# Local attention: where the sum over the five neighbours is made, VectorE or GpSimd, in a conv, attention and expert kernel

## The chip, the cores and the metric

The kernel runs on one core of one Trainium2 chip, as a single launch. The metric is the device time of one execution in microseconds (us); the kernel before took 1706.36 us, the median of 3 runs from 1702.01 to 1708.77. The engines are called by their short names of the profile: PE (TensorE matmul), PEld (TensorE weight load), DVE (VectorE), ACT (ScalarE), POOL (GpSimd) and SP (SyncE, which issues most of the DMAs). The SBUF is the on-chip memory with 128 partitions; a PSUM bank holds 128x512 f32 results of TensorE.

## What is computed

Eight images of 128 channels and 32x32 pixels go through three layers: a conv attention over the 1024 pixels, an attention layer on tokens (a global attention of 8 heads beside a local one of 4 heads, a fusing MLP, two layer norms, an MLP), and a mixture of 8 experts with routing. The change is in the local attention alone:

```
kp, vp = pad k, v by 2 tokens on either side          # window of 5 neighbours
scores[s, h, w] = sum_d q[s, h, d] * kp[s + w, h, d] / sqrt(32)
attn = softmax over the 5 neighbours w (those outside masked)
o[s, h, d] = sum_w attn[s, h, w] * vp[s + w, h, d]    # <- this sum over w
x_local = o @ out_w.T + out_b
```

## The kernel before, in words

Tokens lie on partitions, 128 at a time, so that an image has 8 tiles of tokens. The local attention takes two tiles at a time: a group g, four groups for each of the 8 images (b), 32 groups in all. One group runs through these steps, all with tiles that exist once:

- `local_dot`: SP loads the keys and values of the window (`kv_win`, 1280 columns of k and v for each tile) and the queries (`ql_tok`) from DRAM, once the products of the group before are made (semaphore `lpv_made`); POOL multiplies queries and keys into `lprod` [128, 2, 5, 128] by two instructions of 640 columns (L1364), once the group before has been summed (`ol_made`).
- `local_max`: DVE sums over the 32 columns of a head (L2280), adds the mask, takes the maximum over the neighbours and subtracts it; ACT takes the exponential.
- `local_sum`: DVE sums and divides (L2296 to L2301); POOL multiplies the weights with the values, again into `lprod` (two instructions, L1371), and raises `lpv_made`.
- `local_out`: DVE sums `lprod` over the five neighbours by one TENSOR_REDUCE (L2308) of 1280 columns into 256, which reads with a stride of 128, and raises `ol_made`. For the first group of an image it also waits until TensorE has transposed the local result of the image before (`o_channels`), for `ol_tok` is one tile.

Around this, for each image: the maxima pass (L1578 on PE makes a 128x512 score tile, L2242 on DVE takes its maximum, `gmax`, 128 tiles), the scores pass (L1597 on PE, L1969 on ACT, the exponential), the product with the values (L1609), the conv attention of the next image (L1511 on PE and `cmax` L2175 on DVE, L1525, L1533) and the tail of the image before (`fuse1`, `ffn1` with the SiLU product `hid` L2313 on DVE, residuals, statistics, whose factors POOL works out in 11 small instructions, L1329 to L1339, the affine steps on POOL, the logits, ranks and `route`, eight indirect DMAs by POOL, L1407). Images 0 and 7 fill and empty this pipeline; the experts follow from 1540 us on.

The order of the steps in each engine's queue is fixed when the program is built. A planner lists every step with the engine, the us that it takes and the us until its result arrives (the table `PARTS`), packs them by list scheduling, and then moves single steps of single images by a few us, as a list says (`SHIFTS`, 47 entries: step, image, us). Each engine walks its own list; SP's list orders the DMA issues too. An engine takes its instructions strictly in order, and waits on semaphores.

Of the kernel before, what the change touches and what calls it, by code (L numbers as in the profile page):

```python
# [31 lines left out]
ALU = mybir.AluOpType  # L32
ACT = mybir.ActivationFunctionType
AX = mybir.AxisListType
# [16 lines left out]
WIN = 5  # L51
# [103 lines left out]
    "local_dot": [("sp", 0.9, 6.0), ("pool", 3.6, 0.2)],  # L155
    "local_max": [("dve", 2.1, 0.2), ("act", 0.25, 0.2)],
    "local_sum": [("dve", 0.7, 0.2), ("pool", 2.55, 0.2)],
    "local_out": [("dve", 2.3, 0.2)],
    "fuse1": [("pe", 1.73, 0.3), ("act", 1.2, 0.1), ("dve", 0.75, 0.2)],
    "ffn1": [("pe", 0.88, 0.3), ("act", 1.2, 0.1), ("dve", 0.75, 0.2)],  # L160
    "fuse2": [("pe", 1.74, 0.3), ("dve", 0.6, 0.1)],
# [47 lines left out]
ZERO_ROWS_FROM = 150.0  # L209
FIRST_WEIGHTS, WEIGHTS = 3, 20  # L210
SHIFTS = [
    ("norm_t2", 6, -3.0), ("fuse1", 6, -3.0), ("x1_channels", 3, -6.0), ("stats_u", 6, 3.0),
    ("conv_qk", 7, 3.0), ("ranks", 0, -6.0), ("stats_u", 6, -25.0), ("global_v", 2, 3.0),
    ("conv_guard", 2, -12.0), ("end_norm_v", 7, 25.0), ("local_sum", 7, 12.0), ("chain local", 0, 12.0),
    ("end_stats", 7, -25.0), ("norm_v", 5, 6.0), ("chain split", 3, 3.0), ("local_out", 0, 3.0),
    ("stats_t2", 5, -25.0), ("logits", 5, -3.0), ("stats_v", 3, -3.0), ("ranks", 2, -6.0),
    ("global_qk", 1, -3.0), ("pv_group", 6, -12.0), ("norm_t2", 2, -3.0), ("split", 1, 6.0),
    ("x_tokens", 2, -3.0), ("key_stacks", 3, -6.0), ("pv_group", 7, -12.0), ("conv_guard", 0, 3.0),
    ("fuse1", 6, 6.0), ("norm_t2", 2, 3.0), ("x_tokens", 1, 12.0), ("global_qk", 3, -12.0),
    ("a_channels", 3, -3.0), ("query_stacks", 2, -25.0), ("ffn2", 2, -3.0), ("split_low", 2, 12.0),  # L220
    ("chain split", 2, 12.0), ("chain queries", 6, -6.0), ("o_channels", 6, 3.0), ("guard", 1, 3.0),
    ("guard", 3, -6.0), ("split_low", 1, -6.0), ("query_stacks", 2, -6.0), ("fuse1", 6, -3.0),
    ("conv_pv", 2, -3.0), ("n2_channels", 6, 3.0), ("conv_max", 0, 3.0),
]

KEEP_OVER = 0.6
# [419 lines left out]
def hybrid_kernel(nc, x, wq, bq, wk, bk, wv, bv, g_in_w, g_in_b, g_out_w, g_out_b, t_in_w, t_in_b, t_out_w,  # L646
# [16 lines left out]
    with ctx:  # L663
        def sb(name, shape, dt=F32):
            return ctx.enter_context(nc.sbuf_tensor(name, shape, dt))

        def sem(name):
            return ctx.enter_context(nc.semaphore(name))
# [74 lines left out]
        lprod = sb("lprod", [P, 2, WIN, C])  # L743
# [3 lines left out]
        ol_tok = sb("ol_tok", [P, NT, C])  # L747
# [110 lines left out]
        lpv_made = sem("lpv_made")  # L858
        ol_made = sem("ol_made")
        tail_full = sem("tail_full")  # L860
# [60 lines left out]
        def after(eng, s, count):  # L921

            if not isinstance(count, int) or count > 0:
                eng.wait_ge(s, count)
# [63 lines left out]
        def tail_count(b, use):  # L988


            if use[0] == "global_v":
                return (0 if isinstance(b, int) and b == 0 else (b - 1) * (TAIL_TURNS + 2) + 2) + use[1]
            return b * (TAIL_TURNS + 2) + 4 + TAIL_TURN[use]
# [25 lines left out]
        def walk(name_, steps):  # L1019

            for b, (name, *args) in orders[name_]:
                steps[name](b, *args)
# [70 lines left out]
        def _(sp):  # L1093
# [85 lines left out]

            def local_dot(b, g):  # L1180
                if not (isinstance(b, int) and b == 0 and g == 0):
                    after(sp, lpv_made, b * 4 + g)
                for out_ in lqkv_out:
                    after(sp, out_, (b + 1) * HT * 32)
                after(sp, pads_zeroed, PAD_LOADS * 16)
                win = bass.AP(kv_d, (b * (N + 2 * PAD) + 2 * g * P) * 2 * C,
                              [[2 * C, P], [P * 2 * C, 2], [1, WIN * 2 * C]])
                sp.dma_start(kv_win[:, :, :, :].rearrange("p i w c -> p i (w c)"), win).then_inc(kv_in, 16)
                sp.dma_start(ql_tok[:, :, :],
                             ql_d[b, 2 * g * P:(2 * g + 2) * P, :].rearrange("(i p) c -> p i c", p=P))\  # L1190
                  .then_inc(kv_in, 16)
# [5 lines left out]
            def end_store(b, h):  # L1197
# [6 lines left out]
                          conv_guard=conv_guard, local_qkv=local_qkv, key_stacks=key_stacks, query_stacks=query_stacks,  # L1204
                          guard_rows=guard_rows,
                          local_dot=local_dot, store_t2=store_t2))


# [50 lines left out]
        def _(pool):  # L1259
# [52 lines left out]
            def wide(i, n=HT):  # L1312
                return (bc[:, i, :] if isinstance(i, int) else i)[:, None, :].to_broadcast([P, n, C])
# [54 lines left out]
            def local_sum(b, g):  # L1368
# [5 lines left out]
                        kv_win[:, i, :, C:2 * C].rearrange("p w (h d) -> p w h d", d=LD), ALU.mult)  # L1374
                m.then_inc(lpv_made, 1)

            def bias(b):
                after(pool, recalled, (b + 1) * 32)
                if b == 0:
                    pool.tensor_tensor(bc[:, BC["gn_b"], :], bc[:, BC["gn_b"], :], bc[:, BC["ffn_b2"], :], ALU.add)\  # L1380
                        .then_inc(rows_summed, 1)
                pool.tensor_tensor(a_old[:, :, :], a_old[:, :, :], wide(BC["fus_b2"], NT), ALU.add)\
                    .then_inc(bias_added, 1)
                pool.tensor_tensor(t_old[:, :, :], t_old[:, :, :], wide(fnb_bc[:, :], NT), ALU.add).then_inc(t_bias, 1)
# [39 lines left out]
            def end_route(b, h, n):  # L1424
# [4 lines left out]
                                        rows[:, i, :], None, bounds_check=last_slot, oob_is_err=False)\  # L1429
                    .then_inc(rows_out, 16)  # L1430

            walk("pool", dict(end_stats=end_stats, end_affine_u=end_affine_u, end_route=end_route, stats_t=stats_t, local_dot=local_dot, local_sum=local_sum, bias=bias, stats_u=stats_u,
                            affine_u=affine_u, stats_v=stats_v, norm_v=norm_v, stats_t2=stats_t2, route=route))


# [10 lines left out]
        def _(pe):  # L1446
# [6 lines left out]
            def transpose_weight(i):  # L1453
                if i >= MAX_BANKS:
                    pe.wait_ge(weights_used, i - MAX_BANKS + 1)
                _, _, r = NAT[i]
                turn(max_ps[i % MAX_BANKS][:, 0:r], nat[0:r, i * C:(i + 1) * C], r).then_inc(weights_filled, 1)
# [639 lines left out]
        def _(dve):  # L2097
            v = nc.vector

            def copy_weight(i):  # L2100
                name, _, r = NAT[i]
                dve.wait_ge(weights_filled, i + 1)
                ps = max_ps[i % MAX_BANKS]
                if name == "cqk":
                    v.memset(cqkT[:, :], 0.0).then_inc(const_dve, 1)
                    dve.wait_ge(const_dve, 1)
                    v.tensor_copy(cqkT[:, :].rearrange("p (z s d) -> p z s d", z=2, d=D)[:, :, 0:3, :],
                                  ps[:, 0:2 * D].rearrange("p (z s d) -> p z s d", z=2, s=1).to_broadcast([P, 2, 3, D]))\
                        .then_inc(weights_used, 1)
                elif name == "g0":  # L2110
                    v.tensor_scalar(TARGET[name], ps[:, 0:r], 0.25, None, ALU.mult).then_inc(weights_used, 1)
                else:
                    v.tensor_copy(TARGET[name], ps[:, 0:r]).then_inc(weights_used, 1)
# [187 lines left out]
                v.tensor_tensor(ls[:, :, :, :], ls[:, :, :, :], lsum[:, :, None, :].to_broadcast([P, 2, WIN, LH]),  # L2301
                                ALU.mult).then_inc(local_step, 1)

            def local_out(b, g):
                after(dve, lpv_made, b * 4 + g + 1)
                if g == 0 and not (isinstance(b, int) and b == 0):
                    after(dve, tail_full, tail_count(b - 1, ("o_channels", 1, 1)) + 1)
                v.tensor_reduce(ol_tok[:, 2 * g:2 * g + 2, :],  # L2308
                                lprod[:, :, :, :].rearrange("p i w c -> p i c w"), AX.X, ALU.add).then_inc(ol_made, 1)

            def silu(b, use, m, h):
                tail_done(dve, b, use)
                v.scalar_tensor_tensor(hid[:, m, h * HN:(h + 1) * HN], tanh_t[:, :], 1.0, half_t[:, :],  # L2313
                                       ALU.add, ALU.mult).then_inc(hid_made, 1)
# [213 lines left out]
            def end_ranks(b, h):  # L2528
# [7 lines left out]
                for i in range(HT):  # L2536
# [14 lines left out]
                           end_stats=end_stats, end_centre=end_centre, end_ffn1=end_ffn1, end_ffn2=end_ffn2, end_norm_v=end_norm_v, end_norm_t2=end_norm_t2,  # L2551
                           end_logits=end_logits, end_ranks=end_ranks, weight=weight, fold=fold, conv_qk=conv_qk, global_qk=global_qk, split_low=split_low, conv_v=conv_v, conv_max=conv_max, conv_guard=conv_guard, conv_pv=conv_pv,
                           stats_t=stats_t, local_qkv=local_qkv, global_v=global_v,
                           max_tile=max_tile, guard=guard, guard_rows=guard_rows, o_tokens=o_tokens, local_max=local_max,
                           local_sum=local_sum, local_out=local_out, fuse1=fuse1, ffn1=ffn1, fuse2=fuse2,
                           ffn2=ffn2, stats_u=stats_u, stats_v=stats_v, 
                           stats_t2=stats_t2, logits=logits, ranks=ranks))

# [104 lines left out]
```

## Time and profile before

| | |
|---|---|
| median of 3 runs | 1706.36 us (1702.01 to 1708.77) |
| the profiled execution | 1706.53 us, of which the span of the trace is 1704.4 us |
| mean granted TensorE clock | 0.956 |
| PE busy, share of the span | 1555.7 us, 91% |
| DVE busy | 1376.1 us, 81% |
| ACT busy | 1005.2 us, 59% |
| POOL busy | 632.1 us, 37% |

The span runs from the first instruction to the last. Matmul ends are modelled in the profile, so that a PE that is shown busy may still have waited a little before a matmul; the waits of the weight loads (PEld) show this better. A group of instructions is shown with its count, its total and mean time, and the idle time of its engine just before it with whoever ended that.

### The profile page before, as it was taken

Reading aid. Unit: us, or ns where it says so; the run is one execution under the profiler, and the core shown is the slowest. Engines: PE = TensorE matmul, PEld = TensorE weight load, DVE = VectorE, ACT = ScalarE, POOL = GpSimd, SP = SyncE. Lnnn points to the kernel's source line nnn. Section 1 sums busy time; section 2 is a strip of 40 time slices with the busy share of each in tenths; the row PEclk is TensorE's granted clock in tenths of the full one; section 3 lists DMA queues with packets and bytes.
Section 4 is the critical chain, followed back from the end, with each engine's and each line's share of the span. In section 5 each row is a group of like instructions: output and inputs, shape, how many; then the busy total and the mean of one; then the engine's idle time right before and its main releaser. Section 6 shows DMA issues by size and latency. Waiting matters only on the chain.

```text
span 1704.4 us, 24899 instructions
## 1 busy us (share of the span) xinstructions
PE 1555.7 (91%) x8479; PEld 783.9 (46%) x8479; DVE 1376.1 (81%) x2823; ACT 1005.2 (59%) x1907; POOL 632.1 (37%) x1030
## 2 busy tenths in 40 slices
PE   6778999999999999999999999999989998879993
PEld 4524334443454345434543454435532332449992
DVE  4378997789888998999798978998988882637984
ACT  2302756666766676767676766766676577315443
POOL 4201301104641454145414542544444156224562
PEclk8866999999999999999999999999999998989996
DMA  2254731144214421432143203521152111033335
GB/s 73 89 155 139 261 97 44 35 121 124 81 48 125 120 81 48 139 107 81 48 147 99 81 25 107 141 90 57 69 150 95 45 69 46 7 88 105 109 118 213
DMA packets 122899, 165.38 MB, mean 97 GB/s; under 512 B 14135, under 2 KB 86892, under 8 KB 122773
## 3 DMA queue, kind: packets, MB, share of 16 engines
q1 hardware_dynamic: 115284, 153.60, 30.0%
q0 software_dynamic: 4608, 7.30, 1.3%
q10 hardware_dynamic: 2880, 2.88, 0.5%
q8 instruction: 68, 1.11, 0.3%
q14 instruction: 59, 0.48, 0.1%
HBM read 104.41 MB, written 61.15 MB: 97 GB/s over the span
## 4 chain that ended last, share of the span: by engine, by line
PE 56%; DVE 24%; ACT 6%; issue 5%; POOL 4%; DMA 4%; SPq 1%; POOLq 0%; ACTq 0%; DVEq 0%
PE bank L1609 9%; PE bank L1578 8%; DVE gmax L2242 8%; PE bank L1597 7%; PE bank L1533 7%; PE bank L1843 4%; DVE cmax L2175 3%; PE bank L1450 3%; PE bank L1525 3%; PE bank L1646 2%; DMA kv_d<-lqkv 2%; PE bank L1636 2%; DVE ol_tok L2308 2%; ACT prob L1969 2%; PE bank L1547 1%
## 5 line engine op out<-in xcount | busy, mean ns | idle before, releaser
L1969 ACT ACTIVATE prob<-bank 128x512 f32<-128x512 f32 x1024 | 572.4, 596 | 275.9 <-PE bank L1597 273.3
L2242 DVE TENSOR_REDUCE gmax<-bank 128x1 f32<-128x512 f32 x1024 | 657.6, 680 | 44.4 <-PE bank L1578 42.8
L1578 PE MATMUL bank<-k_stack,q_stack 96*128 96x512 bf16 x1024 | 395.4, 394 | 32.5 <-DVE gmax L2242 18.9
L1597 PE MATMUL bank<-q_stack,k_stack 99*128 99x512 bf16 x1024 | 388.9, 387 | 23.7 <-ACT prob L1969 18.5
L1609 PE MATMUL bank<-prob,v_tok 128*32 128x512 f32 x2048 | 279.1, 618 | 0.9 <-ACT prob L1969 0.9
L1578 PEld LDWEIGHTS bank<-k_stack,q_stack 96*128 96x128 bf16 x1024 | 99.9, 99 | 263.9 <-DVE gmax L2242 160.3
L1364 POOL TENSOR_TENSOR lprod<-ql_tok,kv_win 128x640 f32<-128x640 f32 x64 | 100.5, 1591 | 317.1 <-DMA ql_tok<-ql_d 269.3
L1597 PEld LDWEIGHTS bank<-q_stack,k_stack 99*128 99x128 bf16 x1024 | 99.4, 98 | 194.7 <-ACT prob L1969 129.3
L1371 POOL TENSOR_TENSOR lprod<-ls,kv_win 128x640 f32<-128x640 f32 x64 | 81.4, 1294 | 281.2 <-DVE ls L2301 281.1
L1533 PEld LDWEIGHTS bank<-cv_tok,cprob 128*128 128x128 f32 x960 | 114.9, 193 | 25.9 <-DVE t_tok L2209 13.0
L1533 PE MATMUL bank<-cv_tok,cprob 128*128 128x129 f32 x960 | 122.3, 280 | 1.9 <-DVE t_tok L2209 1.1
L1440 POOL DMA_INDIRECT y_d<-kv_win,token_e x80 | 82.6, 1033 | 75.8 <-DVE kv_win L2607 56.0
L1918 ACT ACTIVATE cprob<-bank 128x512 f32<-128x512 f32 x120 | 70.8, 599 | 37.1 <-PE bank L1525 33.5
L2175 DVE TENSOR_REDUCE cmax<-bank 128x1 f32<-128x512 f32 x128 | 86.7, 684 | 5.9 <-PE bank L1511 4.8
L1407 POOL DMA_INDIRECT rows_d<-rows,slot x56 | 55.3, 987 | 96.0 <-DVE slot L2407 81.0
L1609 PEld LDWEIGHTS bank<-prob,v_tok 128*32 128x32 f32 x2048 | 40.6, 109 | 97.4 <-issue 63.0
L1329 POOL TENSOR_TENSOR mv<-stats 128x4 f32<-128x4 f32 x58 | 11.9, 205 | 183.4 <-DVE stats L2214 183.4
L2308 DVE TENSOR_REDUCE ol_tok<-lprod 128x256 f32<-128x1280 f32 x32 | 76.3, 2385 | 1.6 <-PE bank L1450 1.6
L1511 PE MATMUL bank<-ck_stack,cq_stack 128*128 128x512 f32 x128 | 69.4, 544 | 8.6 <-DVE cmax L2175 6.3
L1525 PE MATMUL bank<-cq_stack,ck_stack 128*128 128x512 f32 x128 | 69.6, 568 | 4.1 <-ACT cprob L1918 3.1
L1995 ACT ACTIVATE tanh_t<-bank,hcols 128x512 f32<-128x512 f32 x56 | 38.5, 687 | 44.8 <-PE bank L1636 29.8
L1338 POOL TENSOR_TENSOR rstd<-mv,half_pow 128x4 f32<-128x4 f32 x58 | 58.9, 1015 | 4.6
(290 smaller groups left out, 2462.8 us busy)
## 6 DMA issues: line engine op xcount, KB each, us to landing
kv_win<-kv_d SPq DMA_DIRECT2D x32, 1280.0 KB, 5.5
kv_d<-lqkv SPq DMA_DIRECT2D x64, 128.0 KB, 2.3
gparts_d<-cprob SPq DMA_DIRECT2D x24, 256.0 KB
gparts_d<-parts SPq DMA_DIRECT2D x24, 256.0 KB
q_stack<-gparts_d SPq DMA_DIRECT2D x32, 192.0 KB, 3.2
k_stack<-gparts_d SPq DMA_DIRECT2D x16, 384.0 KB, 5.1
rows_d<-rows SPq DMA_DIRECT2D x10, 528.0 KB, 6.3
cprob<-rows_d SPq DMA_DIRECT2D x8, 660.0 KB, 5.4
```

The lines of the kernel that those rows point to most:

```text
L1364: m = pool.tensor_tensor(lprod[:, i, :, :], ql_tok[:, i, None, :].to_broadcast([P, WIN, C]), kv_win[:, i, :, 0:C], ALU.mult)
L1371: m = pool.tensor_tensor(lprod[:, i, :, :].rearrange("p w (h d) -> p w h d", d=LD), ls[:, i, :, :, None].to_broadcast([P, WIN, LH, LD]), k ...
L1440: pool.indirect_dma_start(y_d, bass.IndirectOffsetOnAxis(ap=token_e[e % 2][:, i:i + 1], axis=0), y_e[e % 2][:, i, :], None, bounds_check=l ...
L1525: mm(ps[:, :], ck_stack[:, j * P:(j + 1) * P], cq_stack[:, h * HN:(h + 1) * HN], start=True, stop=True).then_inc(full, 1)
L1533: last = mm(ps[:, 0:C + 1], conv_prob(b, i // HT)[:, j, (i % HT) * P:(i % HT + 1) * P], cv_tok[:, j, :], start=(j == 0), stop=(j == NT - 1))
L1578: mm(max_ps[max_bank(n)][:, :], q_stack[quad][0:KROWS, h, i * P:(i + 1) * P], key_slot(b, quad)[0:KROWS, h, j * HN:(j + 1) * HN], start=Tr ...
L1597: mm(score_ps[n % 2][:, :], key_slot(b, quad)[0:KM, h, j * P:(j + 1) * P], q_stack[quad][0:KM, h, half * HN:(half + 1) * HN], start=True, ...
L1609: last = mm(o_ps[CG * h:CG * (h + 1), :], v_tok[:, j, quad * QH + h, :], prob[:, g % 2, h, :], start=(j == 0), stop=(j == NT - 1))
L1969: nc.scalar.activation(prob[:, g % 2, h, :], score_ps[n % 2][:, :], ACT.Exp).then_inc(exp_made, 1)
L2175: v.tensor_reduce(cmax[:, t // 2, t % 2:t % 2 + 1], ps[:, :], AX.X, ALU.max)\
L2242: v.tensor_reduce(gmax[:, h, i, j:j + 1], max_ps[max_bank(n)][:, :], AX.X, ALU.max)\
L2308: v.tensor_reduce(ol_tok[:, 2 * g:2 * g + 2, :], lprod[:, :, :, :].rearrange("p i w c -> p i c w"), AX.X, ALU.add).then_inc(ol_made, 1)
```

## The change

The sum over the neighbours leaves DVE. POOL makes it right behind its own products, by three additions of contiguous stretches: neighbours 0 and 1 plus 2 and 3 (two stretches of 256 columns, 512 in all), then 0 plus 1 (256 columns), then plus neighbour 4 (256 columns) into `ol_tok`. Each addition waits on a semaphore for the one before, `lpv_made` now counts three per group, and SP's wait for the products is renumbered so that it still ends after the product. The wait for the transposes of the image before (`o_channels`) moves with the last addition into POOL's queue. The planner's entry for the step is now POOL's, 2.8 us instead of 2.3, and the list of moved steps is another one (49 entries), so that the queues of all engines can have another order.

```diff
-    "local_out": [("dve", 2.3, 0.2)],
+    "local_out": [("pool", 2.8, 0.2)],
...
 SHIFTS = [
-    ("norm_t2", 6, -3.0), ("fuse1", 6, -3.0), ("x1_channels", 3, -6.0), ("stats_u", 6, 3.0),
...
+    ("o_tokens", 3, -6.0), ("bias", 3, -6.0), ("guard_rows", 2, -12.0), ("local_out", 0, 25.0),
+    ("ranks", 5, 3.0), ("chain split", 2, -12.0), ("affine_u", 5, -25.0), ("fuse2", 6, -12.0),
...
@@ SP: local_dot
-                    after(sp, lpv_made, b * 4 + g)
+                    after(sp, lpv_made, (b * 4 + g - 1) * 3 + 1)
@@ POOL
+            def local_out(b, g):
+                n = (b * 4 + g) * 3
+                after(pool, lpv_made, n + 1)
+                pool.tensor_tensor(lprod[:, :, 0:2, :], lprod[:, :, 0:2, :], lprod[:, :, 2:4, :], ALU.add)\
+                    .then_inc(lpv_made, 1)
+                after(pool, lpv_made, n + 2)
+                pool.tensor_tensor(lprod[:, :, 0, :], lprod[:, :, 0, :], lprod[:, :, 1, :], ALU.add)\
+                    .then_inc(lpv_made, 1)
+                after(pool, lpv_made, n + 3)
+                if g == 0 and not (isinstance(b, int) and b == 0):
+                    after(pool, tail_full, tail_count(b - 1, ("o_channels", 1, 1)) + 1)
+                pool.tensor_tensor(ol_tok[:, 2 * g:2 * g + 2, :], lprod[:, :, 0, :], lprod[:, :, WIN - 1, :], ALU.add)\
+                    .then_inc(ol_made, 1)
@@ DVE
-            def local_out(b, g):
-                after(dve, lpv_made, b * 4 + g + 1)
-                if g == 0 and not (isinstance(b, int) and b == 0):
-                    after(dve, tail_full, tail_count(b - 1, ("o_channels", 1, 1)) + 1)
-                v.tensor_reduce(ol_tok[:, 2 * g:2 * g + 2, :],
-                                lprod[:, :, :, :].rearrange("p i w c -> p i c w"), AX.X, ALU.add).then_inc(ol_made, 1)
```

## Rows read from the trace of the kernel before

**Rows 1.** The page: busy us and share of each engine.

```profile
PE 1555.7 (91%) x8479; PEld 783.9 (46%) x8479; DVE 1376.1 (81%) x2823; ACT 1005.2 (59%) x1907; POOL 632.1 (37%) x1030
```

**Rows 2.** Busy us by stretch, with PEclk, DMA share and GB/s.

```profile
530.00:620.00 90.00, 84.85 (x438) 36.45 (x438) 84.72 (x155) 58.80 (x114) 36.30 (x61) 1.00 0.41 112
620.00:710.00 90.00, 89.22 (x531) 46.35 (x530) 77.93 (x170) 63.32 (x124) 33.21 (x63) 1.00 0.32 93
350.00:1430.00 1080.00, 1029.72 (x5616) 464.19 (x5616) 936.99 (x1886) 736.05 (x1428) 446.13 (x796) 0.99 0.31 92
```

**Rows 3.** Waits: who waited for whom, us, times, longest.

```profile
PEld bank L1578 <- DVE gmax L2242: 160.3, 285, 2.7
PEld bank L1597 <- ACT prob L1969: 129.3, 285, 1.5
PEld bank L1511 <- DVE cmax L2175: 52.6, 94, 2.6
POOL lprod L1364 <- DVE ol_tok L2308: 47.8, 4, 25.5
```

**Rows 4.** The chain that ended last, by engine.

```profile
PE 56%; DVE 24%; ACT 6%; issue 5%; POOL 4%; DMA 4%; SPq 1%; POOLq 0%; ACTq 0%; DVEq 0%
```

**Rows 5.** The chain's pieces that are the sum: start, us, what.

```profile
175.27 2.30 DVE ol_tok L2308
...
1105.86 0.57 DVE ol_tok L2308
...
1233.48 1.92 DVE ol_tok L2308
```

**Rows 6.** Groups by line: count, busy us, mean ns, idle before and releaser.

```profile
L2308 DVE TENSOR_REDUCE ol_tok<-lprod 128x256 f32<-128x1280 f32 x32 | 76.3, 2385 | 1.6 <-PE bank L1450 1.6
L2600 DVE TENSOR_TENSOR kv_win<-kv_win,prob_e 128x512 f32<-128x512 f32 x16 | 11.1, 692 | 0.5
L1364 POOL TENSOR_TENSOR lprod<-ql_tok,kv_win 128x640 f32<-128x640 f32 x64 | 100.5, 1591 | 317.1 <-DMA ql_tok<-ql_d 269.3 <-DVE ol_tok L2308 47.8
L1371 POOL TENSOR_TENSOR lprod<-ls,kv_win 128x640 f32<-128x640 f32 x64 | 81.4, 1294 | 281.2 <-DVE ls L2301 281.1
L1393 POOL TENSOR_TENSOR a_old<-a_old,bc 128x512 f32<-128x512 f32 x14 | 19.9, 1421 | 1.1
L1401 POOL TENSOR_TENSOR x<-x,t_old 128x512 f32<-128x512 f32 x14 | 17.8, 1270 | 1.1
L1335 POOL TENSOR_TENSOR mv<-mv 128x4 f32<-128x4 f32 x58 | 11.5, 199 | 4.6
L1380 POOL TENSOR_TENSOR bc<-bc 128x128 f32<-128x128 f32 x1 | 0.5, 454 | 10.5 <-DMA a_old<-kept_d 10.5
```

**Rows 7.** The timeline around one sum: weight loads and DVE.

```profile
581.60 2.37 DVE L2308 TENSOR_REDUCE ol_tok<-lprod 128x256 f32<-128x1280 f32 x1
...
584.62 0.19 PEld L1511 LDWEIGHTS bank<-ck_stack,cq_stack 128*128 128x128 f32 x1 [1.12 <-DVE cmax L2175]
...
585.91 0.19 PEld L1511 LDWEIGHTS bank<-ck_stack,cq_stack 128*128 128x128 f32 x1 [0.44 <-DVE cmax L2175]
```

**Rows 8.** The SiLU product: ns min/median/max, first and last start.

```profile
L2313 DVE SCALAR_TENSOR_TENSOR hid<-tanh_t,half_t x56: 668/692/2029, 369.8 to 1396.4; 128x512 f32<-128x512 f32 x56
```

**Rows 9.** The timeline where one such product meets POOL's.

```profile
531.00 3.49 POOL L1364 TENSOR_TENSOR lprod<-ql_tok,kv_win 128x640 f32<-128x640 f32 x2 [25.50 <-DVE ol_tok L2308]
531.38 1.72 DVE L2313 SCALAR_TENSOR_TENSOR hid<-tanh_t,half_t 128x512 f32<-128x512 f32 x1
```

**Rows 10.** Groups by line of 350 to 1430 us: SiLU product and sum.

```profile
L2308 DVE TENSOR_REDUCE ol_tok<-lprod 128x256 f32<-128x1280 f32 x27 | 64.5, 2388 | 1.6 <-PE bank L1450 1.6
L2313 DVE SCALAR_TENSOR_TENSOR hid<-tanh_t,half_t 128x512 f32<-128x512 f32 x56 | 49.9, 891 | 9.7 <-ACT half_t L1873 9.4
```

**Rows 11.** The timeline of POOL at the last image's last group.

```profile
1427.40 2.49 POOL L1371 TENSOR_TENSOR lprod<-ls,kv_win 128x640 f32<-128x640 f32 x2 [3.90 <-DVE ls L2301]
...
1436.05 1.08 POOL L1407 DMA_INDIRECT rows_d<-rows,slot  x1 [6.17 <-DVE slot L2407]
```

More of the change, by code:

```diff
@@ L211 @@
 SHIFTS = [
-    ("norm_t2", 6, -3.0), ("fuse1", 6, -3.0), ("x1_channels", 3, -6.0), ("stats_u", 6, 3.0),
[L213 to L223, printed above, removed]
+    ("o_tokens", 3, -6.0), ("bias", 3, -6.0), ("guard_rows", 2, -12.0), ("local_out", 0, 25.0),
+    ("ranks", 5, 3.0), ("chain split", 2, -12.0), ("affine_u", 5, -25.0), ("fuse2", 6, -12.0),
+    ("split", 4, -25.0), ("norm_v", 1, -25.0), ("local_out", 2, 12.0), ("local_dot", 1, 3.0),
+    ("fuse2", 6, -12.0), ("fuse1", 6, -25.0), ("stats_t2", 3, 3.0), ("query_stacks", 0, -25.0),
+    ("stats_v", 3, 3.0), ("o_channels", 6, -6.0), ("conv_pv", 1, 3.0), ("pv_group", 7, -25.0),
+    ("conv_qk", 2, 3.0), ("norm_u", 6, 6.0), ("split_low", 1, 3.0), ("chain split", 5, 25.0),
+    ("norm_v", 6, -12.0), ("split", 3, 25.0), ("global_qk", 1, -6.0), ("local_dot", 7, -12.0),
+    ("norm_t2", 6, -3.0), ("local_out", 3, -12.0), ("chain split", 4, -25.0), ("norm_t2", 2, -25.0),
+    ("local_sum", 3, -3.0), ("norm_t2", 2, -12.0), ("end_ranks", 7, 25.0), ("conv_max", 0, 3.0),
+    ("stats_v", 1, -25.0), ("a_channels", 4, -3.0), ("chain end0", 7, -3.0), ("o_tokens", 3, 6.0),
+    ("split", 4, -3.0), ("logits", 2, -25.0), ("conv_qk", 2, -3.0), ("ranks", 2, 3.0),
+    ("end_fuse1", 7, -25.0), ("norm_t", 5, -25.0), ("norm_u", 4, 3.0), ("logits", 5, 3.0),
+    ("norm_t", 4, -3.0),
 ]
@@ L1430, in end_route @@
                     .then_inc(rows_out, 16)
-            walk("pool", dict(end_stats=end_stats, end_affine_u=end_affine_u, end_route=end_route, stats_t=stats_t, local_dot=local_dot, local_sum=local_sum, bias=bias, stats_u=stats_u,
+            walk("pool", dict(end_stats=end_stats, end_affine_u=end_affine_u, end_route=end_route, stats_t=stats_t, local_dot=local_dot, local_sum=local_sum, local_out=local_out, bias=bias, stats_u=stats_u,
                             affine_u=affine_u, stats_v=stats_v, norm_v=norm_v, stats_t2=stats_t2, route=route))
@@ L2554, in _ @@
                            max_tile=max_tile, guard=guard, guard_rows=guard_rows, o_tokens=o_tokens, local_max=local_max,
-                           local_sum=local_sum, local_out=local_out, fuse1=fuse1, ffn1=ffn1, fuse2=fuse2,
+                           local_sum=local_sum, fuse1=fuse1, ffn1=ffn1, fuse2=fuse2,
                            ffn2=ffn2, stats_u=stats_u, stats_v=stats_v,
```

## The prediction

> **What bounds the kernel now.** I read the page first, for the load of each engine [rows 1]. PE is shown busy for 91% of the span, DVE for 81%, POOL for 37%. The reader is to see two engines near full and one with room, which is the one that takes the work.
>
> Then the busy times by stretch [rows 2]. From 350 to 1430 us the pipeline is full, with one image each 180 us or so. There DVE is busy for 936.99 of 1080 us (87%) and POOL for 446.13 (41%). Inside one image the two halves differ: from 530 to 620 us DVE is at 94% (84.72 of 90) and PE at 84.85, from 620 to 710 us PE is at 89.22 of 90 and DVE at 77.93. So DVE paces the first half, in which the maxima, the conv maxima, the local attention and the tail meet, and PE the second.
>
> The waits show it from PE's side [rows 3]: weight loads waited 160.3 us for `gmax` and 52.6 us for `cmax`, both DVE's, and 129.3 us for ACT. Part of each wait lies under a matmul that still runs, so 213 us is not a loss, but DVE makes TensorE wait more than ACT does.
>
> Last the chain of waits: PE has 56% of it, DVE 24%, POOL 4% [rows 4]. The sum stands on it 13 times: from 175.27 us to 1233.48, eleven pieces of 2.28 to 2.41 us and two shorter ones (0.57 and 1.92), 28.0 us together; four of the eleven lie between 528 and 606 us, three between 723 and 777 us [rows 5]. So the sum is at times what everything waits for, though it has 32 instances and only 13 count.
>
> **What is removed.** 32 reductions of 2385 ns, 76.3 us of DVE [rows 6], 64.5 us of it between 350 and 1430 us, 27 instances [rows 10]. DVE's load there falls from 937.0 to 872.5 us, 87% to 81%. What that is worth has three readings.
> - By the chain: 28.0 us, if nothing else is just as late.
> - From below: at 581.60 us a sum takes 2.37 us, and the next load that depended on DVE waited 1.12 us, where the same load waited 0.44 us shortly after [rows 7]. So PE lost about 0.6 us more by this sum, for it had other tiles to work on. 13 times 0.6 is 8 us.
> - From above: if DVE's fill of 87% were what the schedule can reach, the 1080 us would shrink with DVE's load, by 64.5 / 937 x 1080 = 74 us.
>
> I take three quarters of the chain's figure, 21 us. The stretches in which the sums stand on the chain are those where DVE is at 94%, where later work moves up by nearly the whole instruction; the quarter is lost where PE or ACT is close behind.
>
> **What is added.** 96 additions on POOL. The one of 512 columns I take from L1401, two SBUF operands and no broadcast: 1270 ns [rows 6]. For 256 columns no row exists; between 454 ns at 128 columns (L1380) and 1270 ns at 512 a column costs (1270 - 454) / 384 = 2.1 ns, so 454 + 128 x 2.1 = 726 ns. A group costs 1270 + 2 x 726 = 2722 ns, and two handovers of 4.6 / 58 = 0.08 us each (L1335 waits for the instruction before it), 2.9 us in all. From below, L1371 makes 640 columns in 1294 ns, 2.0 ns each, 1024 columns in 2.1 us; from above, L1393 at 1421 ns for 512 gives 3.1 us. 32 groups are 87 us of POOL, 74 us of them (27 groups) from 350 to 1430 us: POOL goes from 41% to 48% there. It hides in POOL's idle time: POOL waited 281.1 us before L1371 for DVE's weights alone [rows 6]. From product to `ol_tok` takes 2.9 us and no longer queues behind DVE; in the last image the product ended at 1429.9 us, and POOL then idled for 6.17 us before `route` [rows 11], so the additions fit there too.
>
> The 47.8 us in which POOL waited for the sum before `local_dot` [rows 3] also go. They were idle time of an engine with room; I count nothing for them. The first group of an image still can't be summed before `o_channels` of the image before; that wait now stands in POOL's queue, and what is behind it is the next `local_dot` and the statistics of the tail. The statistics need `o_channels` too, and `local_dot` had to wait for the sum before, so I price it at nothing.
>
> **Contention.** The product `hid` reads two SBUF tiles and takes 692 ns at the median, but up to 2029 [rows 8], and its slow cases lie beside POOL's products: at 531 us one takes 1.72 us, and POOL's pair 3.49 us [rows 9]. The mean of the 56 is 891 ns [rows 10], 199 over the median, 11.1 us in all. 74 us more of POOL are 17% more chances if every one of its 446 us counts [rows 2], 1.9 us of DVE; if only the products do, 54 of 64 of (100.5 + 81.4) us [rows 6], 153 us, they are 48% more, 5.3 us. I take 3 us, half of it on the chain; with POOL's own delay 2 us, with 0 and 5 as bounds.
>
> The Trainium skill speaks against the change here. "SBUF — State Buffer", section "Who interferes with whom", says that a VectorE instruction with two SBUF inputs contends with a GpSimd instruction that reads SBUF, each shutting the other out for its whole length, and that `tensor_reduce` never contends on this chip. The trace agrees with the first part, 668 against 2029 ns [rows 8]. By that rule the old sum disturbed nobody and the new ones disturb `hid`; the sum above already has it. "GPSIMD Engine Reference", section 4.1, sends elementwise work and sums along a row to VectorE, GpSimd being about two times slower. The trace agrees in kind: 512 columns take 692 ns on DVE (L2600) and 1270 on POOL (L1401), 1.8 times [rows 6]. But the strided reduction takes 2385 ns against 2.7 us, so this step gets only 14% longer on the emptier engine.
>
> **The new order.** All queues may differ, DMA issues too. The trace can't show it. What an order can win or lose is the chain's time that is neither PE nor DVE: ACT 6, issue 5, POOL 4 and DMA 4% [rows 4], 19% of 1704, 324 us. A change of 4% of that, 13 us, either way is my bound, and 0 the value, being a guess between the two.
>
> **The sum.** -21 + 2 + 0 = -19 us on the profiled execution's 1706.5 us, 1687.5; that execution is within 0.2 us of the median, so I predict 1687 us.
>
> **Rivals.**
> - *PE and ACT stand right behind DVE.* PE is shown busy for 1029.72 of 1080 us [rows 2] and its waits for ACT are 129.3 us [rows 3]. Then each sum gives back 0.6 us: -8 + 2 = -6, 1700 us. For it speaks the share of PE on the chain, against it the 94% of DVE. Chance 0.20.
> - *DVE paces more than the chain shows.* The chain is one path of many; 19 sums not on it may have delayed a near one. Half the upper reading, 37 us, gives 1670 us. For it speak the 213 us of loads that waited for DVE. Chance 0.24.
> - *POOL's queue becomes the wait: slower.* The sum stands ahead of a tail's statistics, whose 11 steps and power cannot start until it is done, 2.9 us each time, and their result releases ACT and PE. POOL has 4% of the chain now, 68 us. If 14 of the 27 sums stood so, 41 us would be lost against 19 won, 1728 us; it decides from 19 / 2.9 = 7 such sums on. Against it: POOL idles over half of the time. A milder form, 10 sums, gives 1717. Chance 0.11.
>
> My forecast has 0.45 (1675 to 1697). A difference that this kernel's measurement can tell from none is about 0.5%, 8.5 us: 1697.8 to 1714.9 is "same". Faster is 0.45 + 0.24 = 0.69, same 0.20, slower 0.11. The range reaches down to 28 + 13 us of gain less contention, 1667, and up to the first rival with a poor order, 1700 + 10 = 1710.
>
> **What the profile after would show.** No reduction of `lprod` into `ol_tok` on DVE, its busy time down by 70 to 75 us; three POOL groups, of 1.27, 0.7 and 0.7 us; POOL busy near 720 us; the mean of `hid` at 0.92 to 0.97 us; loads' waits for `gmax` and `cmax` below 213 us by some 15 to 40; the chain's share of DVE below 24%, of POOL not above 6%. The forecast is wrong if POOL's additions or statistics appear on the chain with over 30 us more, if the waits for `gmax` stay and merely move to ACT, or if a DMA such as the window's load arrives later.

## The result, and the profile after

The changed kernel takes 1698.39 us (median of 20 runs), before 1706.36 us (20 runs). The ratio is 0.9957, 95% interval 0.9945 to 0.9969: 7.3 us or 0.43% faster, under the 0.5% that I had set as the bound of a difference. I had forecast 1687 us, 19 us faster. The interval excludes both no change and my forecast. (One of the 20 runs took 2942 us; it is left out of the ratio.)

All profiled times of the changed kernel are of one execution, 1701.38 us with a span of 1699.6. The page after, in the parts that answer to [rows 1] and [rows 4], busy times first and then the chain by engine:

```profile
PE 1550.0 (91%) x8475; PEld 784.8 (46%) x8475; DVE 1310.6 (77%) x2791; ACT 1004.8 (59%) x1907; POOL 721.2 (42%) x1126
...
PE 63%; DVE 18%; ACT 6%; DMA 5%; issue 4%; POOL 3%; SPq 1%; POOLq 0%; ACTq 0%; DVEq 0%
```

DVE lost 65.5 us (1376.1 to 1310.6) and POOL gained 89.1 (632.1 to 721.2). DVE's share of the chain fell from 24 to 18%, some 100 us, and PE's rose from 56 to 63%, about as much. The chain went over to TensorE, and hardly became shorter.

The busy times by stretch, beside [rows 2]:

```profile
530.00:620.00 90.00, 87.11 (x469) 40.65 (x469) 77.49 (x157) 60.04 (x117) 40.98 (x77) 1.00 0.39 114
620.00:710.00 90.00, 89.03 (x512) 42.85 (x511) 76.27 (x167) 65.85 (x126) 40.36 (x60) 1.00 0.28 89
350.00:1430.00 1080.00, 1029.60 (x5617) 467.03 (x5616) 881.92 (x1879) 738.07 (x1431) 524.12 (x878) 0.98 0.30 92
```

In the stretch that DVE had filled to 94% it is at 86% now (77.49 of 90). TensorE has 469 matmuls in it against 438, but over the 1080 us 5617 against 5616: what it gained in this half of the image it did not keep.

The waits of the weight loads, beside [rows 3], and POOL's wait in its new step:

```profile
PEld bank L1593 <- DVE gmax L2257: 145.0, 248, 5.0
...
PEld bank L1612 <- ACT prob L1984: 117.0, 251, 2.7
...
POOL ol_tok L1389 <- PE bank L1465: 102.5, 6, 27.4
...
PEld bank L1526 <- DVE cmax L2190: 52.4, 96, 1.1
```

The loads' waits for `gmax` fell by 15 us, those for `cmax` not at all (52.6 to 52.4). The third row is the wait for `o_channels`, which now stands in POOL's queue: six times, 102.5 us. It cost nothing that could be measured: `moved_last_add` below has the same wait (113.7 us) and is level with a kernel whose sum is not on POOL. The new instructions themselves, and the product `hid`, min/median/max in ns:

```profile
L1381 POOL TENSOR_TENSOR lprod<-lprod x32: 1263/1272/2143, 148.2 to 1422.2; 128x512 f32<-128x512 f32 x32
L1384 POOL TENSOR_TENSOR lprod<-lprod x32: 721/726/1199, 149.5 to 1423.6; 128x256 f32<-128x256 f32 x32
L1389 POOL TENSOR_TENSOR ol_tok<-lprod x32: 721/725/1059, 150.3 to 1424.4; 128x256 f32<-128x256 f32 x32
...
L2321 DVE SCALAR_TENSOR_TENSOR hid<-tanh_t,half_t x56: 675/692/2023, 359.8 to 1386.6; 128x512 f32<-128x512 f32 x56
```

The additions take what I had worked out: 1272, 726 and 725 ns at the median against 1270, 726 and 726. What an addition costs on its engine was not the mistake.

### The profile page after: what moved, and what is told of

Read it like the earlier page. It is cut to its first block, busy times and chain, and to the rows that moved or that the text cites. A ratio compares the mean times of both kernels' runs of the same rounds, so it can differ in the third digit from the quotient of the medians.

```text
span 1699.6 us, 24956 instructions
## 1 busy us (share of the span) xinstructions
PE 1550.0 (91%) x8475; PEld 784.8 (46%) x8475; DVE 1310.6 (77%) x2791; ACT 1004.8 (59%) x1907; POOL 721.2 (42%) x1126
## 4 chain that ended last, share of the span: by engine, by line
PE 63%; DVE 18%; ACT 6%; DMA 5%; issue 4%; POOL 3%; SPq 1%; POOLq 0%; ACTq 0%; DVEq 0%
PE bank L1624 11%; PE bank L1593 9%; PE bank L1612 9%; PE bank L1548 7%; DVE gmax L2257 6%; PE bank L1858 4%; PE bank L1465 4%; DVE cmax L2190 3%; PE bank L1540 2%; PE bank L1651 2%; PE bank L1661 2%; ACT prob L1984 2%; DMA kv_d<-lqkv 2%; PE bank L1567 1%; PE bank L1562 1%
## 5 line engine op out<-in xcount | busy, mean ns | idle before, releaser
L1612 PE MATMUL bank<-q_stack,k_stack 99*128 99x512 bf16 x1024 | 393.9, 391 | 23.9 <-ACT prob L1984 16.9
L1612 PEld LDWEIGHTS bank<-q_stack,k_stack 99*128 99x128 bf16 x1024 | 100.0, 99 | 191.2 <-ACT prob L1984 117.0
L1389 POOL TENSOR_TENSOR ol_tok<-lprod 128x256 f32<-128x256 f32 x32 | 24.2, 756 | 104.5 <-PE bank L1465 102.5
L2241 DVE TENSOR_TENSOR lqkv<-bank,bc 128x384 f32<-128x384 f32 x64 | 35.4, 553 | 35.4 <-DMA kv_d<-lqkv 24.5
```

The costliest lines, as they stand in the source:

```text
L1612: mm(score_ps[n % 2][:, :], key_slot(b, quad)[0:KM, h, j * P:(j + 1) * P], q_stack[quad][0:KM, h, half * HN:(half + 1) * HN], start=True, ...
```

## The experiments

Every run is compared with runs of the kernel before on the same chip; a gain or loss in us is the ratio's distance from 1 times 1706. "Old queues" are those of the kernel before, "new queues" those of the changed one.

### The sum alone and the plan alone

The kernel `moved_only` has the old plan, with the sum handed to GpSimd at its planned time. The kernel `plan_only` has the new plan, with the reduction handed back to VectorE.

```diff
+            if step[1][0] == "local_out":
+                engine = "pool"       # moved_only; plan_only: "dve"
```

> Queues of the kernel before, planned with its own costs and list of moves; only the sum itself is made by GpSimd, at the place in GpSimd's queue that its planned time gives. Theory A (TensorE and ScalarE stand right behind VectorE, so 76 us off VectorE is worth little): 0.3 to 0.7% faster than before, 1695 to 1701 us, like the changed kernel. Theory B (the sum is worth its 19 to 28 us and the new order took most of it back): 1.1 to 1.6% faster, 1679 to 1687 us. Theory C (GpSimd's additions delay a chain of their own, and the new order is what wins): same or slower than before, 1706 us or more.

Measured: ratio 1.0026 (1.0010 to 1.0041), 4 us slower than before. The move without its plan is no gain at all. Of the three theories only C allowed this time.

> Queues of the changed kernel, planned with its costs and its list of moves, but the sum is VectorE's one reduction again, at its planned time. Theory A: the new order alone is neutral and VectorE's load costs 5 to 10 us against the changed kernel, so 1703 to 1709 us. Theory B: slower than before by 12 to 20 us, 1718 to 1726 us. Theory C: faster than the changed kernel, under 1698 us.

Measured: 1.0162 (1.0140 to 1.0185), 28 us slower than before and 35 us slower than the changed kernel. None of the three ranges held it. So the new order took nothing back from the sum; with the sum on DVE it loses.

### Relief and load of VectorE in the old queues

One kernel copies one neighbour in place of the sum (`one_neighbour_dve`), the other makes the sum twice (`twice_dve`).

```diff
-                v.tensor_reduce(ol_tok[:, 2 * g:2 * g + 2, :],
-                                lprod[:, :, :, :].rearrange("p i w c -> p i c w"), AX.X, ALU.add).then_inc(ol_made, 1)
+                v.tensor_copy(ol_tok[:, 2 * g:2 * g + 2, :], lprod[:, :, 0, :]).then_inc(ol_made, 1)   # one_neighbour_dve
...
+                v.tensor_reduce(... the same ...).then_inc(again, 1)       # twice_dve: ahead of the reduction
+                after(dve, again, b * 4 + g + 1)
```

> The kernel before, with the sum left out: VectorE only copies the product of one neighbour (256 columns) into the result, so the other four are not in it. It takes some 2 us from VectorE for each of 32 groups and adds nothing to GpSimd: the ceiling of what relief of VectorE is worth with the old queues. Theory A: 0.3 to 0.8% faster, 1693 to 1701 us. Theory B: 1.2 to 1.8% faster, 1676 to 1686 us. If it is far faster than the kernel with the sum on GpSimd in the old queues, what GpSimd adds is the cost.

Measured: 0.9981 (0.9967 to 0.9995), 3 us faster (1 to 6 by the interval), at the slow edge of theory A and far from B. It is not the whole sum that left DVE: the 32 copies still take 12.9 us. The page says that DVE was relieved of 60 us, and what became of the chain:

```profile
PE 1550.0 (91%) x8479; PEld 784.6 (46%) x8479; DVE 1316.5 (78%) x2823; ACT 1005.0 (59%) x1907; POOL 632.1 (37%) x1030
...
PE 64%; DVE 16%; ACT 7%; issue 5%; POOL 5%; DMA 2%; SPq 1%; POOLq 0%; ACTq 0%; DVEq 0%
```

PE's share is 64% here, 8 points up, DVE's 8 points down. The 28.0 us of [rows 5] were gone, and the kernel was 3 us shorter: another way through the program, by TensorE's queue, was as long within 3 us. In the timeline around the place of [rows 7], it is now DVE that waits for TensorE:

```profile
580.87 0.69 DVE L2175 TENSOR_REDUCE cmax<-bank 128x1 f32<-128x512 f32 x1 [0.51 <-PE bank L1511]
```

> The kernel before with the reduction made twice on VectorE, 76 us more of its time and one short wait for each. If VectorE paced the kernel (87% busy, at 94% in the first half of an image), 76 us more cost 30 to 60 us, 2 to 3.5% slower. If TensorE stood right beside it on both sides (theory A), the cost is near what relief gives, 5 to 15 us; a cost far above the gain would say that the old load is just at the knee, where VectorE begins to be the pace.

Measured: 1.0529 (1.0505 to 1.0552), 90 us slower for 76 us of extra reductions, above the 30 to 60 us that I had expected if VectorE paces the kernel. DVE's share of its chain is 30%:

```profile
PE 54%; DVE 30%; issue 6%; ACT 5%; POOL 3%; DMA 2%; SPq 0%; POOLq 0%; ACTq 0%; DVEq 0%
```

Here the load did set the time. The busy times of 350 to 1430 us are:

```profile
350.00:1430.00 1080.00, 997.18 (x5274) 453.28 (x5273) 953.40 (x1816) 681.61 (x1315) 400.69 (x710) 0.96 0.29 88
```

DVE is shown busy for 88% of the stretch (953.40 of 1080), against 87% before [rows 2]: the time grew until the doubled sums fitted in at nearly the same fill, and 76.3 / 0.87 = 88 us. The two sums stand on the chain for 106.9 us, the one before for 28.0. So 60 us less give 3, and 76 us more cost 90: the old queues stood near a knee. Where exactly between the two loads it lies was not tried. Some of the 90 us may be the lower clock (0.96 here, 0.99 before; see the last section), and each sum made twice also holds the group's next step back by 2.4 us: POOL's wait for it rose from 47.8 to 73.9 us. Neither was tried apart.

### What else stands in the way

TensorE was relieved by making the maxima products for half of the keys, which VectorE reads twice, so that its own time stays: in the old queues PE's busy time fell from 1555.7 to 1484.0 us, DVE's from 1376.1 to 1372.8.

```diff
-                mm(max_ps[max_bank(n)][:, :], q_stack[...], key_slot(b, quad)[0:KROWS, h, j * HN:(j + 1) * HN], ...)
+                mm(max_ps[max_bank(n)][:, 0:HN // 2], q_stack[...], key_slot(b, quad)[0:KROWS, h, j * HN:j * HN + HN // 2], ...)
...
-                v.tensor_reduce(gmax[:, h, i, j:j + 1], max_ps[max_bank(n)][:, :], AX.X, ALU.max)
+                v.tensor_reduce(gmax[:, h, i, j:j + 1], max_ps[max_bank(n)][:, None, 0:HN // 2].to_broadcast([P, 2, HN // 2]), AX.XY, ALU.max)
```

> The kernel before, with TensorE relieved instead of VectorE: each of the 1024 maxima products is made for 256 keys only, and VectorE reads these 256 columns twice, so that its reduction keeps 512 columns. The guard of the softmax is then the maximum over half of the keys. It takes 1024 x 0.11 = 110 us of streaming from TensorE, 80 us of it between 350 and 1430 us. If VectorE and TensorE stand side by side in the queues of before (theory A), it gives little, as the relief of VectorE did: under 15 us. If TensorE alone is the wall, 40 us or more.

Measured: 0.9919 (0.9887 to 0.9951), 14 us faster, at the edge of what I had called little.

> The same edit in the changed kernel, in which VectorE already has 60 us less to do. Theory A, both engines side by side: now that both are relieved it gives clearly more than in the kernel before, 20 to 60 us below the changed kernel's 1698. If it gives no more than there, the wall in the changed kernel is neither engine's load but the order of the queues or ScalarE.

Measured: 0.9854 (0.9811 to 0.9896) against before, 25 us; that is 18 us below the changed kernel by the ratios. This is at the lower edge of theory A's range, and not clearly apart from the 14 us in the old queues.

Both reliefs in the old queues:

> The kernel before, with both reliefs: VectorE copies one neighbour in place of the sum, which alone gave 3 us, and the maxima products are made for half of the keys, which alone gave 14 us. If the two engines stand side by side, each hiding the other's relief, the two together give clearly more than 17 us: 30 us or more. If the order of the queues and the latencies between engines are the wall, they add up, 15 to 20 us.

Measured: 0.9861 (0.9838 to 0.9885), 24 us. The single gains add up to 17, with some 6 us of uncertainty, so that the 7 us between are not clear of the noise. If the two engines hide any relief of each other, it is less than theory A wanted.

Then ScalarE, by the exponential of half of each score tile, and all three together:

```diff
-                nc.scalar.activation(prob[:, g % 2, h, :], score_ps[n % 2][:, :], ACT.Exp)
+                nc.scalar.activation(prob[:, g % 2, h, 0:HN // 2], score_ps[n % 2][:, 0:HN // 2], ACT.Exp)
...
-                prob[:, g % 2, h, :],                                       # read by the product with the values
+                prob[:, g % 2, h, None, 0:HN // 2].to_broadcast([P, 2, HN // 2]),
```

> The kernel before with ScalarE relieved: the exponential is taken of the first 256 of the 512 queries of each score tile only, and the product with the values reads these twice, so that TensorE streams as many columns as before. 1024 x about 0.25 us, some 250 us, leave ScalarE. If ScalarE's throughput stands beside the others, it gives as much as TensorE's relief did (14 us) or more; if it was the short path of the fixed order (the exponential's latency between two TensorE steps that share two banks), also. Under 5 us if ScalarE matters to nothing while VectorE and TensorE are as they are.

Measured: 0.9938 (0.9916 to 0.9959), 11 us, between the two bounds; ACT's busy time fell by 190.5 us (1005.2 to 814.7), not 250.

> The three reliefs together in the old queues: one neighbour copied, half of the maxima products, half of the exponentials. If each engine hides the others' relief, it is far below the kernel with the first two (1683 us): 1600 to 1650 us. If the fixed order with its latencies is the wall, the reliefs only add: 1655 to 1680 us.

Measured: 0.9742 (0.9726 to 0.9758), 44 us; the three single gains add up to 28. The page of it shows what a kernel looks like from which 64 us of VectorE, 87 of TensorE and 200 of ScalarE were taken:

```profile
PE 1468.8 (89%) x8479; PEld 779.6 (47%) x8479; DVE 1312.4 (79%) x2823; ACT 805.2 (49%) x1907; POOL 630.5 (38%) x1030
...
PE 47%; DVE 28%; POOL 9%; issue 6%; ACT 5%; DMA 3%; SPq 1%; POOLq 0%; ACTq 0%; DVEq 0%
```

It is 44 us shorter, and PE is still shown busy for 89%. At 1660.93 us it lies where I had expected it if the fixed order is the wall, and yet the gains did more than add up: 44 against 28, clear of the noise, so the engines hide some of each other's relief. Most of what was taken from them turned into idle time. That the order of the queues, planned for the old durations, holds the rest is my inference from this; what speaks for it is that the same relief gives 37 us in another order, as shown below.

### What the additions cost GpSimd

In the old queues the moved sum is slower than no sum on DVE by 0.45% (1.0026 against 0.9981), 8 us. First the place: ten of the 24 sums of groups 1 to 3 had steps of the tail between the product and themselves (the expectation below says eight, a miscount).

```diff
+        for step in [s for s in pool_ if s[1][0] == "local_out" and s[1][1]]:
+            pool_.remove(step)
+            pool_.insert(pool_.index((step[0], ("local_sum", step[1][1]))) + 1, step)
```

> As the kernel with the sum on GpSimd in the old queues (0.26% slower than before), but the sums of groups 1 to 3 of every image stand directly behind their own products in GpSimd's queue; eight of those 24 stood behind steps of the tail (affine, statistics), or in front of which these steps had to wait longer. If the place in GpSimd's queue is what costs, 0.3 to 0.6% faster than that kernel, 1700 to 1705 us. If what costs is the additions as such (contention, GpSimd's load), within 3 us of it, 1708 to 1713.

Measured: 1.0019 (1.0002 to 1.0036); the difference to `moved_only`, 0.07%, is within the intervals. Then the length, only the last addition kept, in the old queues (`moved_last_add`) and in the new (`last_add_only`):

```diff
-                pool.tensor_tensor(lprod[:, :, 0:2, :], lprod[:, :, 0:2, :], lprod[:, :, 2:4, :], ALU.add).then_inc(lpv_made, 1)
-                pool.tensor_tensor(lprod[:, :, 0, :], lprod[:, :, 0, :], lprod[:, :, 1, :], ALU.add).then_inc(lpv_made, 1)
```

> The old queues with the sum in GpSimd's queue, but only the last of the three additions (0.73 of 2.72 us, neighbours 1 to 3 left out). If the 8 us between the moved sum and no sum come from the length of the additions (tail steps held back, contention with the SiLU product), this regains 5 us or more, 1701 to 1706 us. If they come from the place in the queue, it stays at 1708 to 1713 us.

Measured: 0.9980 (0.9963 to 0.9997), 8 us below `moved_only` and level with the copy on VectorE. So it is the length of the additions, 2.0 us and two handovers in each group, that costs in the old queues, and not the place of those 24 sums.

> The changed kernel with the first two of the three additions left out (neighbours 1, 2 and 3 are not in the sum): GpSimd loses 2.0 us and two handovers in each of 32 groups, 66 us. If GpSimd's additions hold back the chain of the local attention or disturb VectorE, it is 5 to 10 us faster, 1688 to 1693 us. If GpSimd has room for them, as I forecast, within 3 us of the changed kernel's 1698.

Measured: 0.9947 (0.9925 to 0.9969) against the changed kernel's 0.9957: 2 us, within the intervals. In the new queues GpSimd has room for the two additions.

> The changed kernel with the last addition made four times more (same result), each behind a wait: some 3.2 us more in each of 32 groups, 103 us of GpSimd. If GpSimd has room in the new queues in both directions, under 8 us slower than the changed kernel, 1698 to 1706. If it stands at a knee as VectorE did in the old queues (76 us more cost 90), 1750 us or more. Between: the sum's length on GpSimd already costs where it meets the tail's steps.

Measured: 1.0063 (1.0033 to 1.0093), 18 us above the changed kernel for 101 us more of POOL (721.2 to 822.6), whose chain share went from 3 to 9%:

```profile
PE 59%; DVE 16%; POOL 9%; ACT 7%; DMA 4%; issue 4%; SPq 1%; POOLq 0%; ACTq 0%; DVEq 0%
```

No knee like VectorE's, but not free either.

Part of the length is contention. The mean of `hid` from 350 to 1430 us, in four kernels: the old queues with one neighbour copied, the same with the sum on POOL, the new queues with one neighbour copied, and the changed kernel:

```profile
L2312 DVE SCALAR_TENSOR_TENSOR hid<-tanh_t,half_t 128x512 f32<-128x512 f32 x56 | 49.4, 882 | 22.5 <-ACT half_t L1873 22.2
```

```profile
L2322 DVE SCALAR_TENSOR_TENSOR hid<-tanh_t,half_t 128x512 f32<-128x512 f32 x56 | 54.1, 967 | 26.3 <-ACT half_t L1889 26.0
```

```profile
L2315 DVE SCALAR_TENSOR_TENSOR hid<-tanh_t,half_t 128x512 f32<-128x512 f32 x56 | 43.4, 775 | 9.8 <-ACT half_t L1876 9.6
```

```profile
L2321 DVE SCALAR_TENSOR_TENSOR hid<-tanh_t,half_t 128x512 f32<-128x512 f32 x56 | 49.0, 875 | 10.9 <-ACT half_t L1888 10.7
```

With the additions on POOL, the mean of `hid` is 85 ns higher in the old queues and 100 in the new, 4.8 and 5.6 us over 56. The single instructions show why. In each of the four timelines, a `hid` during which no POOL instruction runs takes at most 695 ns; those that meet one average 1.07 to 1.19 us, up to 2.04. What differs is how many of the 56 meet one: 22 and 31 in the old queues, without and with the additions, and 13 and 25 in the new. That agrees with the Trainium skill's "SBUF — State Buffer", section "Who interferes with whom", on a VectorE instruction with two SBUF inputs.

So the mean depends on the order as well as on POOL's load. With the copy it is 882 ns in the old queues and 775 in the new, with the reduction 891 ([rows 10]) and 845 (`plan_only`). That is why the changed kernel (875) shows less than the one before, and a comparison of those two hides the effect.

Contention is at most a part of the 8 us in the old queues. When two of the three additions were left out (`moved_last_add`), `hid` fell from 967 to 935 ns, 1.8 us in all, and DVE's whole busy time by 4.5 us (1316.6 to 1312.1), for a gain of 8. In `moved_behind` DVE's busy time fell by as much (to 1312.0) with every addition in place, and the kernel gained 1 us, within the noise. What is left is the time by which the additions hold back POOL's own later steps; this follows by exclusion, and no run shows it by itself.

### Relief in the new queues, and the lists

> Queues of the changed kernel, with VectorE copying one neighbour (0.3 us) where the reduction stood in the kernel that was 1.6% slower than before. Nothing is on GpSimd. If VectorE's 2.4 us in a plan that has no room for them are all that made that kernel slow, this is at the changed kernel's time or a little below, 1690 to 1698 us, so that the same relief is worth some 36 us here against 3 in the old queues. If it stays above 1710 us, the new queues need the sum in GpSimd's queue for another reason.

Measured: 0.9947 (0.9928 to 0.9966), against 1.0162 with the reduction there: the relief that was worth 3 us in the old queues is worth 37 us in the new ones. It stands level with the changed kernel (0.9957) and with `last_add_only`. So in the new queues the sum on GpSimd costs nothing that can be measured against a copy on VectorE. The chain of waits had more to say here than in the old queues: in `plan_only` the sum stands on it for 49.7 us, of which the copy gave back 37; in the kernel before for 28.0, of which it gave back 3. PE is shown busy for 94% of 350 to 1430 us in `plan_only` (1017.96 us) and for 95% in the kernel before, so that PE's share did not tell the two cases apart.

The lists of moves, first the new plan with the old list:

> The changed kernel, planned anew with GpSimd's cost for the sum, but with the list of moves of the kernel before. If the new list is what gives the gain (after the sum alone, in old queues, cost 0.26%), this is at or above 1706 us, perhaps 1715 to 1735, since the old list was made for another plan. If planning with the right engine is enough, 1695 to 1703 us.

Measured: 1.0052 (1.0035 to 1.0068), 9 us slower than before. Then both kernels with an empty list:

```diff
-SHIFTS = [ ... ]
+SHIFTS = []
```

> The kernel before, planned with an empty list of moves. It shows what the old list is worth: if lists are worth about as much as a queue order can win by single moves, 10 to 30 us slower than before, 1716 to 1736 us; if the list is small change, under 5 us.

Measured: 1.0082 (1.0058 to 1.0106); the old list is worth 14 us to the old kernel.

> The changed kernel, planned with an empty list of moves: beside the kernel before with an empty list it is the change without either list. If moving the sum to GpSimd and planning for it is worth about 0 to 8 us, this is that much faster than the other; if the gain of 7 us came only with the new list, it is equal or slower.

Measured: 1.0029 (1.0014 to 1.0043); the new list is worth 12 us to the new one. Without lists the change is worth 1.0029 against 1.0082, 9 us; with each its own list 7 us. The list made for one plan did not help in the other: old list with new plan 1.0052, against 1.0029 for none, 4 us slower and hardly clear of the noise.

## Why the prediction was wrong

**What bounds the kernel.** Right in one direction: when DVE's load went up, the time went up with it (`twice_dve`, 90 us for 76). Wrong was to infer from a filled engine on the chain that less load gives time.

**What the removed reduction is worth, the step that failed.** I took 21 us: three quarters of the chain's 28.0, because at 94% fill "later work moves up by nearly the whole instruction". In unchanged queues it measured 3 us for 60 of the 76 us of DVE, and `moved_last_add`, which leaves nothing of the sum on DVE, gave 3 us too. That is under my lower reading of 8. Another path, most of it TensorE's, was as late within 3 us: the 28.0 us were gone from the chain, DVE's share fell from 24 to 16% and PE's rose by as much. The chain of waits shows one longest path and not how far behind the next one is. The upper reading, by which the time follows DVE's load at a fill of 87%, held for more load (88 us worked out, 90 measured) and not for less.

**The additions.** Their durations were right within 2 ns at the median: 2.72 us a group, POOL from 41 to 49% (524.12 of 1080). Their price of 2 us was mis-sized where no plan makes room: 8 us in the old queues, by their length. The effect on `hid`, 4.8 us of DVE's time, was in my range of 1.9 to 5.3, but it is not what most of the 8 us come from. In the new queues the price is nil within 4 us. The wait for `o_channels`, which I priced at nothing, cost nothing that could be measured.

**The new order.** I put it at 0, with 13 us either way. From the moved sum in the old queues (1.0026) to the changed kernel (0.9957) it brought 12 us. So where I wrote -21 + 2 + 0, this path of experiments gives -3 + 8 - 12 = -7. It adds up to the measured -7.3 by construction, and another path has other terms: first the new order, +28, then the sum off DVE, -35. The terms are not independent, which my sum took for granted: the new order is worth 12 us with the sum on POOL, and costs 28 us with the sum on DVE.

**The rivals.** The time fell near the first one, "PE and ACT stand right behind DVE", 1700 us, to which I had given 0.20. That is luck: its sum is -8 + 2 with no gain from the order, and measured are -3, +8 and -12. Its picture is half right. The three engines hide some relief of each other (44 us together against 28 singly), but taking work from two of them still gave only 24 us. POOL as a new bound did not come, except mildly in `moved_only`, 4 us slower, with POOL's share of the chain at 6%.

**What I said the profile would show.** DVE down by 70 to 75 us: 65.5, a miss. The durations of all its instructions, added up, fell by 72.2 us (1517.7 to 1445.5): the 76.3 less some 4 us by which others grew, 3 of them in two products of 1024 columns (L2178). The other 7 us are overlap: records of neighbours overlap by about 0.1 us, and the busy time counts that once. POOL near 720: 721.2. The mean of `hid` at 0.92 to 0.97 us: 0.875, a miss, for the new order has fewer of them beside POOL's work than the old order would. The loads' waits for `gmax` and `cmax` down by 15 to 40 us: 15.5. POOL's share of the chain not above 6%: 3%. DVE's below 24%: 18%. Of my signs of a wrong forecast, POOL on the chain and waits that move to ACT did not appear (the loads' waits for ACT fell from 129.3 to 117.0 us); DMA has 5% of the chain against 4. None of these marks could have told 7 us from 19.

**What stays open.** Which waits of the fixed order hold the 1080 us after the reliefs was not found: the three-relief kernel spreads its chain over PE 47, DVE 28 and POOL 9%. How the 8 us of the additions in the old queues divide between contention and held-back steps was bounded and not measured apart. What the lower clock costs in each kernel is known by correlation alone. A better version than the changed kernel did not come out; those that are faster leave work out.

## What to carry to other kernels

The time of an instruction on the chain of waits was an upper bound of what its relief gave, and a poor estimate: 3 us of 28.0 in one order of the queues, 37 of 49.7 in another. So take the instruction out, or make it cheap, with the queues unchanged, before you price the gain; and double it as well, for the two sides can differ (3 us against 90 here). Where the order of every queue is planned, price the move and the plan together: here the move without its plan lost 4 us, the plan without the move lost 28, and both together won 7. A list of fine moves belongs to its plan; the old list in the new plan was no better than none. The share for which engines are shown busy could not tell the case in which relief pays from the one in which it does not.

## What the runs showed of the hardware

The granted clock may have eaten some of the gain. Over 19 runs of the changed kernel it was 0.9514 in the mean, over the 23 runs of the kernel before beside `moved_only` 0.9575. Among the 19 runs the time falls by 7.9 us for each 0.01 of the clock (0.942 went with 1704.5 us, 0.958 with 1691.9), among the 23 by 5.7. By the first figure 0.006 would be about 5 us, and by the same estimate `twice_dve` (0.937 against 0.958) owes some 16 of its 90 us to the clock, and `half_maxima_before` and `three_relieved` (0.949 and 0.947 against 0.960 and 0.958) each lost some 9 us to it. This is a correlation between runs and was not tried by an experiment. In the trace much of the loss lies where image 7 drains, here the changed kernel by stretch (PE, PEld, DVE, ACT, POOL busy, then the clock):

```profile
1370.00:1399.00 29.00, 24.58 (x139) 9.83 (x137) 17.46 (x40) 21.52 (x41) 12.46 (x29) 1.00 0.15 51
1399.00:1413.00 14.00, 11.89 (x39) 2.10 (x40) 1.75 (x8) 9.46 (x21) 12.98 (x29) 0.52 0.36 114
1413.00:1423.00 10.00, 8.39 (x57) 3.50 (x55) 3.68 (x10) 8.22 (x19) 4.87 (x5) 0.99 0.00 0
1423.00:1437.00 14.00, 11.13 (x38) 2.31 (x32) 5.89 (x24) 6.62 (x14) 6.91 (x8) 0.52 0.04 14
```

PE was busy for 24.58 of the 29 us before the clock fell to its lower level of 1.2 GHz (0.5), and for 8.39 of 10 before it fell again; in the full pipeline it is busy for 95% and the clock stands at 2.4 GHz in nearly every stretch. From 1380 to 1440 us the mean clock was 0.77 after and 0.86 before:

```profile
1380.00:1440.00 60.00, 48.42 (x215) 13.60 (x212) 20.11 (x67) 40.81 (x82) 36.32 (x68) 0.77 0.17 56
```

```profile
1380.00:1440.00 60.00, 52.70 (x266) 17.32 (x262) 31.11 (x82) 45.84 (x93) 29.89 (x60) 0.86 0.16 53
```

The first row is of the changed kernel, the second of the kernel before. It is tempting to say that earlier finished supporting work leaves TensorE thinner at the drain, and the clock lower. The runs do not bear that out as it stands: in `one_neighbour_dve` PE is as thin in these 60 us (48.04 us busy, DVE 20.83), and the mean clock is 0.94. What decides whether the clock falls there stays open.
